# Experts' first product: one pass of 512 columns for the high weights, halves added on ScalarE and VectorE

## The diff under test

The rows' parts `xe_hi` and `xe_lo` become neighbours in one tile, and the high weights are multiplied by both in one matmul of 512 columns; the low weights' pass of 256 columns adds into the first half of the bank. Each half `f` has a bank of its own, so a quarter takes two banks. ScalarE copies the second halves of both banks into `relu`, VectorE adds the first halves to it, ScalarE takes the relu in place, squares it into `h_hi`, and squares it a second time into `hsq`, which VectorE did before. ScalarE's split of unit `KU + g` moves from behind the squares to between the copy and the relu.

```diff
-        xe_hi = sb("xe_hi", [P, DC, CAP], F32R)
-        xe_lo = sb("xe_lo", [P, DC, CAP], F32R)
+        xe = sb("xe", [P, DC, 2, CAP], F32R)
+        xe_hi, xe_lo = xe[:, :, 0, :], xe[:, :, 1, :]
...
+        def h_banks(g):
+            k = (2, 0, 4, 2)[g]
+            return ps[:, k:k + 2, :]
...
 # ScalarE, hidden
-                    nc.scalar.activation(relu[:, g % 2, :], ps[:, 2 + g, :], ACT.Relu).then_inc(relu_ok, 1)
+                    nc.scalar.activation(relu[:, g % 2, :].rearrange("p (f n) -> p f n", f=2),
+                                         h_banks(g)[:, :, CAP:2 * CAP], ACT.Copy).then_inc(lo_copied, 1)
+                    unit_split(e, KU + g, first)
+                    act.wait_ge(sum_ok, KU * e + g + 1)
+                    nc.scalar.activation(relu[:, g % 2, :], relu[:, g % 2, :], ACT.Relu).then_inc(relu_ok, 1)
                     act.wait_ge(relu_ok, KU * e + g + 1)
                     hi(h_hi[:, 2 * g:2 * g + 2, :].rearrange("p f n -> p (f n)"), relu[:, g % 2, :], h_hi_ok,
                        func=ACT.Square)
-                    unit_split(e, KU + g, first)
+                    if not first or g >= 2:
+                        act.wait_ge(h_lo_ok, KU * e + g - 1)
+                    nc.scalar.activation(hsq[:, g % 2, :], relu[:, g % 2, :], ACT.Square).then_inc(hsq_ok, 1)
...
 # VectorE, hidden
-                    dve.wait_ge(relu_ok, KU * e + g + 1)
-                    if not first or g >= 2:
-                        dve.wait_ge(h_lo_ok, KU * e + g - 1)
-                    stt(hsq[:, g % 2, :], ps[:, 2 + g, :], 0.0, relu[:, g % 2, :], ALU.max, ALU.mult
-                        ).then_inc(hsq_ok, 1)
+                    dve.wait_ge(lo_copied, KU * e + g + 1)
+                    part = relu[:, g % 2, :].rearrange("p (f n) -> p f n", f=2)
+                    tt(part, h_banks(g)[:, :, 0:CAP], part, ALU.add).then_inc(sum_ok, 1)
                     unit_split(e, KU + g)
...
 # TensorE, hidden
-                    if not first:
-                        pe.wait_ge(hsq_ok, KU * (e - 1) + g + 1)
-                    elif g == 2:
-                        pe.wait_ge(g_out, NT)
+                    if g == KU - 1:
+                        pe.wait_ge(sum_ok, KU * e + 1)
+                    elif not first:
+                        pe.wait_ge(sum_ok, KU * e if g == 0 else KU * (e - 1) + g + 1)
+                    elif g:
+                        pe.wait_ge(g_out, NT - 2 + g)
...
                     for f in range(2):
+                        both = h_banks(g)[:, f, :]
                         for c in range(DC):
                             at = c * CAP + f * P
-                            op = mm3(ps[:, 2 + g, f * CAP:(f + 1) * CAP], wu_hi[:, g, at:at + P], wu_lo[:, g, at:at + P],
-                                     xe_hi[:, c, :], xe_lo[:, c, :], c == 0, c == DC - 1)
+                            def hi_pass(start, stop):
+                                return nc.tensor.matmul(both, wu_hi[:, g, at:at + P],
+                                                        xe[:, c, :, :].rearrange("p k n -> p (k n)"),
+                                                        start=start, stop=stop)
+                            if c == 0:
+                                hi_pass(True, False)
+                            op = nc.tensor.matmul(both[:, 0:CAP], wu_lo[:, g, at:at + P], xe_hi[:, c, :],
+                                                  start=False, stop=False)
+                            if c:
+                                op = hi_pass(False, c == DC - 1)
```

More of the change, by code:

```diff
@@ L247, in build @@
         h_done, relu_ok, h_hi_ok, h_lo_ok = sem("h_done"), sem("relu_ok"), sem("h_hi_ok"), sem("h_lo_ok")
+        lo_copied, sum_ok = sem("lo_copied"), sem("sum_ok")
         y_done, ry_ok, r_ok = sem("y_done"), sem("ry_ok"), sem("r_ok")
@@ L356, in slots_view @@
         def slots_view(xe):
-            return xe[:].rearrange("p c (s k) -> p c s k", k=32)
+            return xe.rearrange("p c (s k) -> p c s k", k=32)
         def tile(b, j):
```

## What the kernel has to compute

```python
h = jnp.square(jax.nn.relu(jnp.einsum('ecd,edf->ecf', expert_in, w_key)))   # E=16, C=256, D=512, F=1024
expert_out = jnp.einsum('ecf,efd->ecd', h, w_value)
out_pad = jnp.concatenate([expert_out.reshape(E * C, D), zeros], axis=0)
y = out_pad[slot].reshape(B, T, D)
r = sigmoid(jnp.einsum('btd,ed->bte', xr, w_recept))
return r * y
```

## The kernel as it stood

| What | Value |
|---|---|
| Time, median of 3 runs | 1038.88 us (1037.11 to 1038.96) |
| Profiled execution, its own time | 1038.96 us |
| Its span in the profile | 1037.2 us |
| TensorE, matmuls, busy | 1020.9 us (98%) |
| VectorE busy | 720.7 us (69%) |
| ScalarE busy | 549.9 us (53%) |
| GpSimd busy | 520.9 us (50%) |
| Chain that ended last, on TensorE | 83% |

### Its profile

How to read it: one execution, slowest core, us unless ns; L and a number is a source line. 1 busy time by engine, 2 the same in 40 slices (tenths; PEclk the granted TensorE clock), 3 DMA queues, 4 the chain that set the end, 5 groups by cost and what they waited for, 6 DMA issues and landing times.

```text
span 1037.2 us, 15553 instructions
## 1 busy us (share of the span) xinstructions
PE 1020.9 (98%) x5276; PEld 870.5 (84%) x5276; DVE 720.7 (69%) x934; ACT 549.9 (53%) x964; POOL 520.9 (50%) x422
## 2 busy tenths in 40 slices
PE   8999999999999999999999999999999999999997
PEld 6778878888888888888888888799999999999995
DVE  5786485468575477576467576688888878888873
ACT  4336465346464355454355455376666566666563
POOL 0073355456356365356374478534555444455544
PEclk9999999999999999999999999999999999999999
DMA  7700022411142411143301153799999999999973
GB/s 248 262 20 1 21 74 100 162 41 64 54 170 103 171 34 54 56 177 109 132 28 46 61 166 121 232 287 248 241 271 260 241 263 274 238 261 267 247 223 40
DMA packets 160377, 157.27 MB, mean 152 GB/s; under 512 B 73784, under 2 KB 123448, under 8 KB 158280
## 3 DMA queue, kind: packets, MB, share of 16 engines
q1 hardware_dynamic: 149928, 129.33, 41.7%
q0 software_dynamic: 10400, 27.31, 10.6%
HBM read 115.42 MB, written 41.21 MB: 151 GB/s over the span
## 4 chain that ended last, share of the span: by engine, by line
PE 83%; DVE 4%; issue 1%; DMA 1%; ACT 1%; POOL 0%; SPq 0%; POOLq 0%; DVEq 0%; ACTq 0%
PE ps L1260 27%; PE ps L1262 27%; PE ps L1261 27%; PE ps L1301 1%; DVE xr_part L879 1%; DMA xk_slots<-xk,row_idx 0%; DVE pT_lo L707 0%; DMA xrow<-xk_slots 0%; DVE xr_part L876 0%; DVE ps L855 0%; DVE x L837 0%; PE ps L1391 0%; SPq L452 0%; DVE prob_t L929 0%; DVE neg_max L922 0%
## 5 line engine op out<-in xcount | busy, mean ns | idle before, releaser
L707 DVE TENSOR_TENSOR wu_lo<-w_raw,wu_hi 128x1024 fp32r<-128x1024 f32 x128 | 188.0, 1497 | 26.4 <-ACT wu_hi L522 25.8
L1221 POOL TENSOR_TENSOR h_lo<-hsq,h_hi 128x512 fp32r<-128x512 f32 x64 | 99.3, 1552 | 173.8 <-DVE hsq L1037 173.8
L558 ACT ACTIVATE ps<-prob_t 32x256 f32<-32x256 f32 x368 | 139.3, 379 | 24.0 <-DVE prob_t L929 19.7
L1260 PE MATMUL ps<-xe_hi,wu_hi 128*128 128x256 f32 x512 | 145.6, 284 | 2.4 <-DVE xe_lo L986 2.4
L1262 PE MATMUL ps<-xe_hi,wu_lo 128*128 128x256 f32 x512 | 145.6, 284 | 0.0
L1261 PE MATMUL ps<-xe_lo,wu_hi 128*128 128x256 f32 x512 | 145.6, 284 | 0.0
L522 ACT ACTIVATE wu_hi<-w_raw 128x1024 fp32r<-128x1024 f32 x128 | 129.7, 1047 | 0.0
L592 ACT ACTIVATE prob<-ps,neg_max 128x1024 f32<-128x1024 f32 x32 | 35.7, 1117 | 134.3 <-DVE neg_max L922 134.3
L662 ACT ACTIVATE relu<-ps 128x512 f32<-128x512 f32 x64 | 38.3, 599 | 124.0 <-PE ps L1262 124.0
L1260 PE MATMUL ps<-v_hi,pT_hi 128*128 128x512 f32 x256 | 101.7, 397 | 0.2
L1260 PEld LDWEIGHTS ps<-xe_hi,wu_hi 128*128 128x128 f32 x512 | 99.0, 193 | 3.4 <-issue 2.8
(11 more groups left out here) (189 smaller groups left out, 2368.6 us busy)
## 6 DMA issues: line engine op xcount, KB each, us to landing
w_raw<-in_L_cond_w_key SPq DMA_DIRECT2D x64, 512.0 KB, 7.4
w_raw<-in_L_cond_w_value SPq DMA_DIRECT2D x64, 512.0 KB, 5.7
g_row<-gate_slots SPq DMA_DIRECT2D x16, 514.0 KB, 5.3
x_in<-in_x SPq DMA_DIRECT2D x8, 1024.0 KB, 5.2
x<-in_x SPq DMA_DIRECT2D x4, 2048.0 KB, 9.0
out<-x SPq DMA_DIRECT2D x4, 2048.0 KB, 9.4
xrow<-xk_slots SPq DMA_DIRECT2D x64, 128.0 KB, 6.0
gate_rows<-xr SPq DMA_DIRECT2D x25, 256.0 KB, 2.0
```

Source lines behind the costliest of these rows:

```text
L558: op = nc.scalar.activation(out, in_, ACT.Copy)
L707: tt(out, in_, hi_part.bitcast(F32), ALU.subtract).then_inc(done, 1)
L1221: tt(h_lo[:, 2 * g:2 * g + 2, :].rearrange("p f n -> p (f n)"), hsq[:, g % 2, :], h_hi[:, 2 * g:2 * g + 2, :].rearrange("p f n -> p (f n)" ...
L1260: nc.tensor.matmul(out, l_hi, r_hi, start=start, stop=False)
```

## Timing with the edit

New time over old: 0.9976, so close to no change.

The changed kernel takes 1036.38 us (median of 8 runs, 1035.13 to 1037.47) where the kernel before takes 1038.84 (8 runs, 1037.11 to 1039.32): a ratio of 0.9976, 95% interval 0.9967 to 0.9986, or 2.5 us less, between 1.5 and 3.4. It became a little faster; slower was forecast.

A forecast was written before the change was run, and what follows sets the result against it. TensorE alone set the pace before; after the change the 22.8 us loop through ScalarE and VectorE would exceed its 22.0. About +3 us over fifteen turns plus 2 to 3 at the end gave 1044 us, range 1034 to 1053.

The forecast's parts named there:

- The gain on TensorE: First product in the experts: one 512-column pass at 0.227 us replaces two totalling 0.240; 6.8 us gained over 16 experts.
- The loop through ScalarE and VectorE: Between experts: closes after some 22.8 us, above TensorE's 22.0; about +3 us over fifteen turns instead of −6.
- Row split and four weight splits: VectorE's part of the loop between sigmoid and transpose: claimed to take 6.04 us.
- Three quarters on ScalarE: Last part of the loop, after the first quarter's relu and two squares: claimed to take 9.75 us.
- the added copy and second square: ScalarE's extra work in each quarter: 0.55 to 0.6 us each, making a quarter about 3.25 us instead of 2.12.
- The transpose and the weighing: Loop steps after the weight splits, before VectorE's first sum: 1.23 us and 1.36 us.
- the VectorE term: VectorE's row split and four weight splits in the loop, 6.04 us, taken from the kernel before.
- The end: Last expert: fourth quarter comes 6 to 7 us after the first product, needed at 4.1; adds 2 to 3 us.
- The other side: First sum sooner, operations overlap, loop under 22.0 us, only the end loses: 1035 us; faster by over 0.2% had chance 0.22.

## Afterwards

### Why the prediction was wrong

**The gain on TensorE: right in kind, too large.** It was to be 6.8 us: two passes of 256 columns (0.240 us) become one of 512 at the second product's pace (0.227), 32 times in each of 16 experts; these paces themselves give 6.7 at most. Measured, the first product fell from 11.51 to 11.25 us, not to 11.1, because a pass of 512 columns takes 0.232 us here. The pace of 0.227 was taken over from the second product without a reason why it should hold; the trace before also had passes of 512 columns at 0.233, in the gate's product (`xrT` by `wrT`, just ahead of the experts). With the 0.03 us that the second product lost as well, a turn fell by 0.29 us, and the fifteen turns together by 4.2 us. With the wider pass alone, relu and squares as before and the second halves computed but not added, the kernel took 1034.17 us, 4.7 us under the kernel before. The wider pass is thus the main cause of the measured gain.

**The loop through ScalarE and VectorE: the step that failed.** From one expert's sigmoid it runs over the splits for the next expert to that expert's first sum, and through ScalarE's four quarters to the next sigmoid. It was to close after some 22.8 us, above TensorE's 22.0, and turn the gain into a loss of 3 us over fifteen turns (two turns at 22.0 and thirteen at 22.8, against 22.4, give rather some 4). It closes after 22.01 us, against a turn of 22.13, so that its lag shrinks with every turn, and TensorE lost no more than about 0.3 us from the second expert's start to the last expert. The mechanism stood and the sum was 0.8 us too large, mainly in two terms. Row split and four weight splits: 5.68 us, not 6.04, all of it in the row split. Three quarters on ScalarE: 9.42, not 9.75, as the added copy and second square cost 0.48 and 0.52 us from start to start rather than 0.55 to 0.6 each. The transpose and the weighing, put in with their busy times, gave 0.07 each, as they overlap their successors by that much. That the loop is real shows when one sigmoid more per expert, 1.08 us, goes on ScalarE: the turn grows to 23.10 us and the kernel to 1050.55 us. ScalarE's idle 2.75 us ahead of the first quarter's copy was no slack.

**Why the VectorE term was too large.** The prediction took the row split's time in the kernel before as if it would hold. From its start to the next operation's that was 1.50 us, as GpSimd's last subtraction of `h_lo` still ran beside it, and is 1.14 after the change; the four weight splits behind it take 4.54 us in both. Between the quarters the same collision made single weight splits of 2.25 us and subtractions of about 2.3, where 1.23 and 1.3 us are what they take alone. In the page SBUF — State Buffer, section "SBUF: two separate sides", the Trainium skill says that a VectorE operation with two SBUF inputs and a GpSimd operation that reads SBUF share one port pair, which whichever starts first holds for its whole length. The trace agrees: the second starter took 2.25 or 2.26 us in place of 1.23 and 1.29, 1.02 and 0.97 more, where 1.17 and 1.11 us of the first operation were left. The change moved the two apart, and the mean split fell from 1497 to 1221 ns. Between the experts this relief gives no time by itself, as TensorE was not waiting there before: with the moved work alone, and three passes of 256 columns, the splits took 1221 ns and the kernel 1039.86 us, 1.0 us more than before. What it does is hold the loop under TensorE's turn: with the 0.36 us that the row split lost, the loop would close after some 22.37 us, over the 22.13 (an estimate from these two traces).

**The end: right in kind, too large.** The last expert's fourth quarter was to add 2 to 3 us of waiting. The wait grew from 0.60 to 1.46 us, and the stretch from the last second product's start to the end from 19.1 to 19.9 us, 0.8 us. The fourth quarter came 6.0 us after the first product's end, the lower end of the 6 to 7 that were forecast, and in the kernel before it had come after 4.9, not after the 4.1 at which it is needed; the 0.60 us already lost before was not taken off. Counted from there, GpSimd's subtraction for it started 2.15 us later than before, but took 1.27 us instead of 2.32, since no weight split ran beside it.

**The sum, and what the runs spread.** From the first matmul of the experts to the end the traces show 368.5 us before and 364.9 after, 3.6 less: 4.2 in fifteen turns and 0.3 in the last first product, less 0.8 at the end. The medians show 2.5, between 1.5 and 3.4. The profiled execution after the change begins the experts 2.1 us later (670.83 against 668.71). That delay arises in the first 12 us: 0.5 us by a late load of the attention's weights, and the rest as TensorE's next passes start 0.43 us apart until 11.4 us, not 0.23. The change does not touch this part, and with the sigmoid done twice in the changed kernel the experts began at 668.76 us again. Single executions differ by such amounts: the eight after the change lie at 1035.1 to 1036.0 and at 1036.8 to 1037.5, four in each. How much of the gap between 3.6 and 2.5 is due to that was not tried.

**The other side.** The way to a faster kernel that the prediction named (the first sum comes sooner, the loop stays under TensorE's 22.0 us, only the end loses, 1035 us) is in the main what happened. It was judged the less likely one on an excess of 0.8 us over TensorE's turn, in a loop whose sum turned out to be known to no better than that. And the margin of 0.12 us is there only because TensorE gained less than forecast: against a turn of 22.0 us, the loop of 22.01 would have been even.

### What to carry to other kernels

A loop across engines that comes out within a few per cent of the bound engine's turn can't be called by adding up busy durations of the old trace: take start-to-start distances, and ask which of them hold a collision that the change itself removes. Idle time on a helper engine is no measure of slack either; go round the loop edge by edge. The pace of an operation, too, is best given as a range over all operations of its size in the old trace: passes of 512 columns ran there at 0.227 and at 0.233 us, and the difference decides half of what a merged pass gains over two at 0.120. And where the wider pass alone is worth 4.7 us and the moved work costs 1.0, look for a way to have the first with less of the second.

### What the runs showed of the hardware that was not expected

A pass of 512 columns took 0.227 us in the second product and 0.232 in the first, at the same granted clock (1.00 in the stretch from 780 to 980 us before the change). It did so both with the narrow passes between the wide ones and with four wide ones side by side, which took 0.93 us. The passes of 256 columns kept about 0.12 us throughout. The two products differ in which operand is held and which streams, but that alone is not the reason: the gate's product holds rows and streams weights, as the second product does, and its passes of 512 columns start 0.233 us apart at the same granted clock. What sets the two paces apart is open.

VectorE's sums, which read one tile from PSUM and one from SBUF, took 0.69 us beside GpSimd's subtractions and were not held up (one at 857.35 us while a subtraction ran from 856.99 to 858.29), where a split that reads two tiles from SBUF took 2.25 us instead of 1.23.
